# Attention's first heads inside the last projection, and a new order of the router and expert stages, in a one-core graph-attention and mixture-of-experts kernel

### What does this kernel compute?

```python
xn = layernorm(x)
q, k, v = xn @ wq.T + bq, xn @ wk.T + bk, xn @ wv.T + bv
q2, k2, v2 = q @ wiq.T + biq, k @ wik.T + bik, v @ wiv.T + biv   # split into 16 heads of 64
mask = -inf everywhere, softplus(edge_type_weights) at the edges, the diagonal always set
out = softmax(q2 @ k2.T / 8 + mask) @ v2                         # per head
x = x + out @ wo.T + bo
xf = layernorm(layernorm(x)) * ln_g + ln_b
top 2 of 8 experts by xf @ router_w, gates = softmax of the two logits
expert(z): h = clip((z@W1+b1) * silu(clip(z@W2+b2))); clip(h@Wo+bo)   # z = layernorm(xf) * eg + eb
x = x + sum of gate * expert(xf)
```

### What was edited?

The projections now run in the order k, q, v. The scores of heads 0 and 1 are placed on TensorE before and in the middle of the last half projection, their softmax on VectorE, ScalarE and GpSimd during it; scores and transposed probabilities get other PSUM banks, and a burst of 24 filler matmuls ahead of attention goes away. The scatter of the mask has four edge groups in flight instead of two. The residual's bias is loaded earlier and added tile by tile, and the constants are built before attention. The router multiplies the centred rows u = (x - mean) * ln_g and scales the small logits afterwards, instead of waiting for the finished layer norm; the last step of the second norm moves from VectorE to ScalarE. The first two experts' token lists are handed over one by one, VectorE takes half of the first expert's scaling, the columns for the later gathers are computed inside expert 0, and in each expert one weight split (`nxt[3]`) moves behind the hidden product. The core of the diff:

```diff
-WARM_UP = 24
-WIN = 2
+WIN = 4
...
-        NAMES = ["v1", "v2", "k1", "k2", "q1", "q2"]
+        NAMES = ["k1", "k2", "q1", "q2", "v1", "v2"]
...
 
         def banks(group):
+            if group == 11:
+                return [B[6], B[7], B[0]]
             return B[0:4] if group % 2 == 0 else B[4:8]
 
...
             sp.wait_ge(score_ready, NT * HEADS)
             for t in range(NT):
                 sp.dma_start(xres[:, t, :], xv[:, t, :]).then_inc(resid_in, 16)
-            for a, b in ((lngb, lng), (lnbb, lnb)):
+            for a, b in ((bob, bo), (lngb, lng), (lnbb, lnb)):
                 sp.dma_start(a, b.partition_broadcast(P)).then_inc(resid_in, 16)
-            sp.wait_ge(o_ready, HEADS)
-            sp.dma_start(bob, bo.partition_broadcast(P)).then_inc(resid_in, 16)
             sp.wait_ge(rows_in, 1)
+            for a, b in ((rws[:, :, :], rw), (lnbc, lnbc_in), (egb[:, 0, :, :], egc), (egb[:, 1, :, :], ebc)):
...
             pool.wait_ge(resid_in, 16 * 6)
+            add_bias(0)
+            pool.wait_ge(o_ready, HEADS)
+            pool.memset(brow_f[:, :], 0.0).then_inc(rows_in, 1)
+            for t in range(1, NT):
+                add_bias(t)
             for t in range(NT):
-                pool.tensor_tensor(xres[:, t, :], xres[:, t, :], bob, ALU.add).then_inc(resid_ready, 1)
-            for t in range(NT):
-
-                for n in range(2):
-                    pool.wait_ge(var_ready, 2 * t + n + 1)
-                    pool.tensor_tensor(fr[:, t, 4 + 2 * n:5 + 2 * n], fr[:, t, n:n + 1], halfneg, ALU.pow).then_inc(fr_ready, 1)
+                pool.wait_ge(var_ready, 2 * t + 1)
+                pool.tensor_tensor(fr[:, t, 4:5], fr[:, t, 0:1], halfneg, ALU.pow).then_inc(fr_ready, 1)
+                pool.wait_ge(var_ready, 2 * t + 2)
+                link(pool.tensor_tensor(fr[:, t, 6:7], fr[:, t, 1:2], halfneg, ALU.pow))
...
+                if i == 11:
+                    exps(0)
                 split_hi(2 * i + 2)
+                if i == 11:
+                    exps(1)
                 split_hi(2 * i + 3)
...
+                if t == NT - 1:
+                    split_hi(32)
+                act.wait_ge(fr_ready, 2 * t + 2)
+                act.activation(xf[:, t, :], xf[:, t, :], ACT.Identity, scale=fr[:, t, 6:7], bias=fr[:, t, 5:6]).then_inc(z_ready, 1)
+                for c in ((29, 30), (31,), ())[t]:
                     split_hi(c)
             act.wait_ge(gap_ready, 1)
...
                 for a in range(2):
+                    if e == 0 and a == 1:
+                        act.wait_ge(dve_scaled, 1)
+                        act.sem_inc(xg_scaled, 1)
+                        act.activation(xg_hi[:, par, 4:8, :].rearrange("p k n -> p (k n)"), xg[:, par, CW:D], ACT.Copy).then_inc(xg_hi_done, 1)
+                        continue
...
             for i in range(12):
+                if i == 11:
+                    dve.wait_ge(mask_in, 16)
+                    maxima(0)
+                    inverse(0, *FIRST_TILE)
+                    inverse(0, *OTHERS)
                 split_lo(2 * i + 2)
+                if i == 11:
+                    maxima(1)
+                    inverse(1, *FIRST_TILE)
+                    inverse(1, *OTHERS)
                 split_lo(2 * i + 3)
                 if i == 0:
                     edge_columns()
                 if 1 <= i < 5:
                     duplicates(i - 1)
                 evac(i)
...
+            def centre(t, h):
+
+                cut = slice(h * CW, (h + 1) * CW)
+                dve.scalar_tensor_tensor(out=u[:, cut], in0=xres[:, t, cut], scalar=fmv[:, t, 0:1], in1=lngb[:, cut],
+                                         op0=ALU.subtract, op1=ALU.mult).then_inc(u_ready, 1)
...
+                    link(dve.bn_stats(xstat[:, t, h, :], xres[:, t, cut]))
+                v, a, b = fmv[:, t, 1:2], fr[:, t, 2:3], fr[:, t, 0:1]
                 link(dve.bn_aggr(fmv[:, t, 0:2], xstat[:, t, :, :].rearrange("p a b -> p (a b)")))
 
-
+                if t:
+                    dve.wait_ge(xf_turned, 2 * t)
+                centre(t, 0)
                 link(dve.tensor_scalar(a, v, EPS, EPS, ALU.add, ALU.mult))
                 dve.tensor_tensor(b, a, v, ALU.add).then_inc(var_ready, 1)
-                link(dve.scalar_tensor_tensor(out=xf[:, t, :], in0=xres[:, t, :], scalar=mean, in1=lngb[:, :],
-                                              op0=ALU.subtract, op1=ALU.mult))
+                centre(t, 1)
+                if t == NT - 1:
+                    dve.wait_ge(bw_ready, 1)
+                    link(dve.tensor_copy(bw, B[2][:, NE:2 * NE]))
+                    for r in range(NT - 1):
+                        scale_logits(r)
+                dve.wait_ge(u_ready, 2 * t + 2)
                 dve.wait_ge(fr_ready, 2 * t + 1)
-                dve.scalar_tensor_tensor(out=xf[:, t, :], in0=xf[:, t, :], scalar=fr[:, t, 4:5], in1=lnbb[:, :],
-                                         op0=ALU.mult, op1=ALU.add).then_inc(xf_ready, 1)
-
-                dve.wait_ge(xf_ready, t + 1)
+                link(dve.scalar_tensor_tensor(out=xf[:, t, :], in0=u[:, :], scalar=fr[:, t, 4:5], in1=lnbb[:, :],
+                                              op0=ALU.mult, op1=ALU.add))
                 both_stats(xf[:, t, :], xstat[:, t, :, :], fmv[:, t, 2:4])
+                link(dve.tensor_scalar(fr[:, t, 3:4], fmv[:, t, 2:3], -1.0, None, ALU.mult))
                 dve.tensor_scalar(fr[:, t, 1:2], fmv[:, t, 3:4], EPS, None, ALU.add).then_inc(var_ready, 1)
-                if t > 0:
-                    split_lo(GNN_CHUNKS + t)
-                dve.wait_ge(fr_ready, 2 * t + 2)
-                dve.wait_ge(xf_turned, 2 * t + 2)
-                dve.tensor_scalar(xf[:, t, :], xf[:, t, :], fmv[:, t, 2:3], fr[:, t, 6:7], ALU.subtract, ALU.mult).then_inc(z_ready, 1)
-
+                if t == 0:
+                    dve.wait_ge(ffn_in, 16 * 10)
+                    link(dve.tensor_copy(brow[:, :], brow_f[:, :]))
+                    dve.tensor_tensor(brow[32:48, :], brow_f[32:48, :], f32(brow[32:48, :]), ALU.subtract).then_inc(rows_ready, 1)
+                elif t == 1:
+                    split_lo(GNN_CHUNKS + 1)
 
             order, first_row = r8[:, 10, :, :], r8[:, 11, :, :]
...
             dve.wait_ge(logits_ready, NT)
-            link(dve.tensor_copy(lg, B[0][:, 0:NT * NE].rearrange("p (t e) -> p t e", t=NT)))
...
+                if e < 2:
+                    dve.wait_ge(tok_summed, e + 1)
+                    dve.tensor_copy(slot_tok[:, e:e + 1], TOK_BANK[e][:, e:e + 1]).then_inc(tok_ready, 1)
...
+            for k in range(4, 8):
+                ins = dve.tensor_scalar(xg[:, 0, k * P:(k + 1) * P], B[6][:, (k % 4) * P:(k % 4 + 1) * P],
+                                        egb[:, 0, 0, k:k + 1], egb[:, 1, 0, k:k + 1], ALU.mult, ALU.add)
+            ins.then_inc(dve_scaled, 1)
             tokens_lo(0, 0)
...
                 if nxt[1]:
...
+                if e == 0:
+                    row_columns()
...
                 dve.wait_ge(chunk_used, up_chunks(e) + 2)
                 if e:
                     dve.wait_ge(h_ready, e)
                 dve.tensor_scalar(x2c[:, :], B[1], 20.0, -20.0, ALU.min, ALU.max).then_inc(x2_clipped, 1)
+                if e == 0:
+                    gate_columns()
                 if nxt[2]:
                     split_lo(nxt[2])
                 if e + 1 < NE:
                     tokens_lo(e + 1, (e + 1) % 2)
-                if nxt[3]:
-                    split_lo(nxt[3])
                 dve.wait_ge(silu_done, e + 1)
                 dve.wait_ge(chunk_used, up_chunks(e) + 4)
                 if e:
                     dve.wait_ge(h_turned, e)
                 link(dve.tensor_tensor(hh[:, :], B[0], sg[:, :], ALU.mult))
                 dve.tensor_scalar(hh[:, :], hh[:, :], 10000.0, -10000.0, ALU.min, ALU.max).then_inc(h_ready, 1)
-                for k in nxt[4:6]:
+                for k in nxt[3:6]:
                     if k:
...
+            def keep_busy(times):
 
                 for _ in range(times):
-                    pe.transpose(bank[:, 0:P], ident[:, :], ident[:, :])
+                    pe.matmul(B[1][:, 0:P], ident[:, :], ident[:, :], start=True, stop=True)
 
...
+                                    pe.wait_ge(group_evacuated, 11)
                                 tok = slice(t * P, (t + 1) * P)
                                 ins = three(banks(group)[t][:, :], (act_hi[:, k, tok], act_lo[:, k, tok]), weight(c, kk),
...
 
-            for i in range(12):
+            for i in range(11):
                 half(i)
-            pe.wait_ge(group_evacuated, 11)
-            keep_warm(B[0], WARM_UP)
+            scores(0)
+            half(11, (0,))
+            scores(1)
+            half(11, (1,))
+            scores(2)
...
             def router(t):
-                pe.wait_ge(xf_ready, t + 1)
+                if t == 0:
+                    pe.wait_ge(ffn_in, 16 * 10)
```

(139 more changed lines are left out.)

116 lines of the change are left out of this document (45 added, 71 removed).

### What does the profiler show before the change?

The page is one execution under the profiler, slowest core; times in us unless marked ns, Lnnn a source line. Parts: engine busy times, 40 slices in busy tenths (PEclk is TensorE's granted clock), DMA queues, the critical chain, the costliest instruction groups (busy, mean ns, idle before and its releaser), DMA issues.

```text
span 559.5 us, 6816 instructions
## 1 busy us (share of the span) xinstructions
PE 513.0 (92%) x2579; PEld 445.1 (80%) x2579; DVE 394.6 (71%) x643; ACT 282.3 (50%) x407; POOL 187.7 (34%) x161
## 2 busy tenths in 40 slices
PE   3899999999999999899999988459999999999994
PEld 3899889999999999788897766446776776776773
DVE  6657877843344344689886866875897897897995
ACT  3435223334224424688885004336778678678540
POOL 5000323533343330869886712231012022000362
PEclk9999999999999999699999969559999999999988
DMA  8369664234433424010015332386869889878453
GB/s 308 113 261 380 202 241 162 85 144 150 152 122 104 151 83 186 0 42 36 0 68 180 145 114 96 130 300 225 319 236 404 323 313 399 327 284 364 152 187 114
DMA packets 20930, 106.33 MB, mean 190 GB/s; under 512 B 4720, under 2 KB 5104, under 8 KB 11168
## 3 DMA queue, kind: packets, MB, share of 16 engines
q1 hardware_dynamic: 15328, 91.53, 43.6%
q0 software_dynamic: 3696, 7.96, 4.4%
q10 hardware_dynamic: 1872, 6.39, 3.3%
HBM read 98.96 MB, written 6.91 MB: 189 GB/s over the span
## 4 chain that ended last, share of the span: by engine, by line
PE 60%; DVE 19%; ACT 9%; issue 6%; POOL 5%; DMA 1%; ACTq 0%; DVEq 0%; POOLq 0%
PE ps L1098 53%; DVE lo L715 10%; ACT xg L632 3%; PE ps L1160 3%; ACT hi L547 2%; POOL xres L473 2%; PE ps L1201 2%; POOL pr L448 1%; DVE hh L1022 1%; ACT xg_hi L636 1%; DMA xg<-z_rows,slot_tok 1%; PE ps L1194 1%; DVE small L720 1%; ACT sg L641 1%; DVE x2c L1011 1%
## 5 line engine op out<-in xcount | busy, mean ns | idle before, releaser
L715 DVE TENSOR_TENSOR lo<-raw,hi 128x2048 fp32r<-128x2048 f32 x70 | 159.2, 2289 | 60.6 <-ACT hi L547 60.6
L547 ACT ACTIVATE hi<-raw 128x2048 fp32r<-128x2048 f32 x70 | 131.7, 1913 | 75.8 <-PE ps L1098 64.9
L438 POOL DMA_INDIRECT mask_rows<-colf,bits x48 | 56.0, 1167 | 134.7 <-DMA mask_rows<-colf,bits 82.8
L448 POOL TENSOR_SCALAR pr<-pr,small 128x384 f32<-128x384 f32 x48 | 58.9, 1247 | 29.3 <-DVE small L833 29.3
L1098 PE MATMUL ps<-xt_hi,hi 128*128 128x384 f32 x192 | 65.3, 340 | 2.2 <-DVE xt_lo L731 2.2
L1098 PE MATMUL ps<-xt_hi,lo 128*128 128x384 f32 x192 | 65.1, 339 | 0.0
L1098 PE MATMUL ps<-xt_lo,hi 128*128 128x384 f32 x192 | 65.1, 339 | 0.0
L1098 PE MATMUL ps<-hi,xg_hi 128*128 128x512 f32 x128 | 53.1, 415 | 1.5 <-DVE xg_lo L972 1.5
L1098 PE MATMUL ps<-lo,xg_hi 128*128 128x512 f32 x128 | 51.3, 401 | 0.0
L1098 PE MATMUL ps<-hi,xg_lo 128*128 128x512 f32 x128 | 51.2, 400 | 0.0
L1098 PE MATMUL ps<-t_hi,hi 128*128 128x384 f32 x128 | 43.0, 336 | 0.0
(11 more groups left out here) (205 smaller groups left out, 1062.0 us busy)
## 6 DMA issues: line engine op xcount, KB each, us to landing
raw<-in_wf SPq DMA_DIRECT2D x42, 1024.0 KB, 7.7
raw<-in_wg SPq DMA_DIRECT2D x28, 1024.0 KB, 5.6
xfb<-in_wf SPq DMA_DIRECT2D x6, 1024.0 KB, 7.8
src_i<-in_srcb ACTq DMA_DIRECT2D x4, 768.0 KB, 5.0
dst_i<-in_dstb ACTq DMA_DIRECT2D x4, 768.0 KB, 9.3
y_rows<-y SPq DMA_DIRECT2D x6, 512.0 KB, 3.0
xin<-in_x SPq DMA_DIRECT2D x3, 512.0 KB, 4.3
xres<-in_x SPq DMA_DIRECT2D x3, 512.0 KB, 4.2
```

The lines of the kernel that those rows point to most:

```text
L438: pool.indirect_dma_start(out=mbuf[:, :], out_offset=bass.IndirectOffsetOnAxis(ap=bits[:, 1, g:g + 1], axis=0), in_=colf[:, 5, g:g + 1], i ...
L448: pool.tensor_scalar(pr[:, h % 3, i, :], pr[:, h % 3, i, :], rinv[:, h % 3, i:i + 1], None, ALU.mult).then_inc(normalised, 1)
L547: act.activation(hi[SLOT[c]][:, :], raws[RAW[c]], ACT.Copy).then_inc(hi_done, 1)
L715: dve.tensor_tensor(lo[SLOT[c]][:, :], raws[RAW[c]], f32(hi[SLOT[c]][:, :]), ALU.subtract).then_inc(lo_done, 1)
```

### How long did it take before?

| what | value |
|---|---|
| time, median of 3 runs | 560.31 us (559.87 to 560.98) |
| the profiled execution's own time, and its span | 561.25 us, 559.5 us |
| busy share of the span: TensorE, VectorE, ScalarE, GpSimd | 92%, 71%, 50%, 34% |
| projections, 17 to 202 us: TensorE busy, granted clock | 185.00 of 185.00 us, 1.00 |
| start of attention, 218.60 to 249.50 us | 28.62 of 30.90 us, 0.83 |
| attention, 249.50 to 290.10 us | 40.60 of 40.60 us, 1.00 |
| output projection, 301.00 to 324.70 us, and 324.70 to 348.00 us | 20.96 of 23.70 us, 0.98; 22.91 of 23.30 us, 0.80 |
| router tail, 348.00 to 373.50 us | 10.48 of 25.50 us, 0.56 |
| first expert, 373.50 to 394.00 us | 19.18 of 20.50 us, 0.88 |
| experts, 394.00 to 520.00 us: TensorE, VectorE, ScalarE busy | 121.73, 107.56, 96.95 of 126.00 us, clock 1.00 |

### Faster or slower?

Faster: a run takes 3.3% less time than it did.

The changed kernel takes 541.77 us (538.78 to 546.12, four runs) against 560.56 us: a ratio of 0.967, 95% interval 0.959 to 0.976. The profiled execution took 539.02 us, its span is 537.0 us, 22.5 us less than before.

The account below looks back on a forecast made before the run. The prediction took TensorE to bound projections and attention without a gap, the time around that going into latency. Five savings, 7.5 + 2.7 + 4 + 2 + 7 = 23 us, gave 537 us, range 530 to 546 us.

Parts of the forecast that it names:

- Start of attention: From the projections' end to the heads' transposes: head 2 at about 232.6 us, head 12 at 277.6; about 7.5 us less.
- should stay full: TensorE's clock ahead of head 0's transposes, 0.83 there before, was to stay full; no separate gain was given.
- Output projection: Residual's bias: with tile 0 added early, TensorE no longer idles 2.7 us there; 2.7 us less.
- the cause that I named: In the output projection, VectorE could not start on the first tile before three additions ended at 318.2 us.
- Router tail and first expert: Logits skip GpSimd's power and full norm, stored rows limit the gather: about 4 us; first expert's second half sooner: about 2.
- Experts: Loop of VectorE and ScalarE, 21.15 us, loses the hidden product's 1.1 us: about 1 us for each of seven, 7 us.
- the new bound: In the expert loop, TensorE's own 20.2 us was to become the bound once the weight split moved.
- The way to the other side: VectorE's wider duplicate search and new steps stall TensorE a few us per projection, expert loop not shorter: about 563 us.

### Why was the prediction right in its sum and wrong in two of its steps?

The forecast was 537 us, 530 to 546; the kernel took 541.77 us against 560.56 us. It gained because TensorE waits less for the other engines in four places, and because in two of them the half clock behind the wait is shorter or gone. The traces give the shares: 7.6 us in the experts, 6.6 us up to the end of attention, 4.8 us in the output projection, 2.9 us in the router tail. Three groups of edits were put back: with one weight split again ahead of each expert's hidden product the kernel took 547.2 us, with the preparation of the output projection back behind attention 549.9 us, with the first two heads behind the projections 549.3 us, against 540.1 us for the changed kernel run again. These losses add to more than the gain, so they are not shares of it. The router tail's edits and the wider scatter of the mask were not put back alone.

- **Start of attention**, forecast 7.5 us less, measured 6.6 us. Head 2's transposes were forecast at 232.6 us and came at 233.64 us; the forecast's own places of head 12, 277.6 instead of 285.62 us, differ by 8.0 us and not 7.5 us. TensorE left the projections 5.0 us later than before (last matmul at 223.27 instead of 218.28 us), not 3.3 us. I wrote that the clock "should stay full" without giving it a price, and its price was the larger part: before, TensorE waited 1.8 us ahead of head 0's transposes, and from there to about 238 us it ran at half clock, its nine transposes in 2.1 us instead of 1.2 us. Filling that wait with 16 useless transposes in the kernel before brought head 4 3.75 us earlier and the kernel from 560.6 to 557.8 us. The overlap itself brought head 0 only 2.0 us earlier, since the two heads' scores and the evacuation of v still stand before it. The Trainium skill, page "TensorE: Matmul & The Clock Gate", part 1, says that idleness throttles the array to half rate and activity releases it; the trace agrees, with 2.18 and 1.20 us for the same nine transposes.
- **Output projection**, forecast 2.7 us less, since tile 0 is added early; measured 4.8 us. TensorE's idle time ahead of the first router transposes, 2.75 us, did go, but the cause that I named was not needed for it, so that step failed: with the bias loaded and added late, and nothing else put back, TensorE waited 0.2 us there and the kernel took 539.2 us. With the constants, the bias and the copies of the experts' bias rows all back behind attention, it took 549.9 us, and TensorE waited 3.2 us. I took the last wait in the chain, the additions, for the cause; ahead of it stood 5.5 us of GpSimd's other work (301.07 to 306.56 us), and VectorE copied beside the additions. Also mis-sized: behind the 2.75 us of idle time before came half clock, at 0.80 between 324.7 and 348.0 us. From its first to its last matmul the stage took 40.7 us at a clock of 1.00 (late bias), 42.3 us at 0.96 and 43.8 us at 0.92 (two profiles of the changed kernel) and, with the idle time back, 50.0 us at 0.86, so by the second profile the gain of this stage would be 3.3 us and not 4.8 us.
- **Router tail and first expert**, forecast 4 and 2 us, measured 2.9 and 1.1 us (first matmul to hidden product, 15.3 to 14.3 us). That the store of the rows becomes the limit was right: GpSimd waited 5.7 us for it ahead of the gather.
- **Experts**, forecast about 1 us for each of seven, measured 1.09 us (21.15 to 20.06 us) in the regular period, and 6.5 us in all, since the step from the first expert to the second did not shorten. 7.0 us of the kernel's time came back with that one split. The mechanism was right, the new bound was not: I expected TensorE, at 20.2 us. The period is still the chain through VectorE and ScalarE without the hidden product; TensorE is busy 19.1 of 20.0 us (424 to 444 us) and waits up to 0.90 us for a weight split.
- **The way to the other side**, a wider search for duplicates that stalls the projections, did come, and small: TensorE waited 0.6 us at 61 us for an evacuation behind it. With four edge groups in flight the mask's load was issued at 172.5 us instead of 207.6 us, well ahead of the first softmax.

In the profiled execution the stages lost 22.5 us, against 23 us in the forecast's sum. That the two are so near is partly luck: the output projection gave 2.1 us more than forecast, and the start of attention, the router tail, the first expert and the experts gave 0.9, 1.1, 0.9 and 0.5 us less. That execution took 539.0 us; the way from there to 541.77 us is the spread of the changed kernel itself: its times run from 538.2 to 546.1 us, those of the kernel before from 559.0 to 561.7 us. Two profiles of it, 2.4 us apart, differ in stretches of half clock at the first projection and in the output projection. What the runs near 545 us did differently stays open.

### What carries over to other kernels?

A wait on TensorE is priced with what its clock loses behind it, here 3.75 us for a wait of 1.8 us (behind one of 0.84 us ahead of the same transposes in the changed kernel the clock stayed at 1.00), so look at the granted clock after each gap and try fillers in the gap first. The last wait in the chain is not the cause while earlier work on the same engine would take its place: put back one piece and then the group, as here the bias alone cost nothing and the whole preparation 8 to 10 us. In a loop over engines with fixed orders, look for what stands in the chain of one period without being needed for the next: moving one 2.3 us split behind a 1.1 us product took that product out of it, at the same busy times.

### What did the runs show of the hardware that was not expected?

- The same program comes to full clock at another time from run to run: in the first projection the matmuls took 0.52 us each up to 20.4 us in one profile of the changed kernel and up to 22.7 us in another, and 0.34 us behind that. The granted-clock column shows 1.00 and 0.67 for 17 to 26 us, so it misses the first of the two stretches; the lengths of the matmuls show it. The Trainium skill, on the same page and part, calls the ramp variable from run to run; these two profiles agree.
- The same wait can be followed by either clock: 0.98 us ahead of a tile's router products was followed by 0.65 between 330 and 334 us in the changed kernel, and by 1.00 with the bias added late.
- Two forms of one 128 by 128 float32 product differ by two: 24 transposes took 2.78 us, 24 plain matmuls with the identity, recorded as 48, 5.52 us.
- GpSimd's addition of one 128 by 1024 tile took 2.4 us with VectorE mostly idle (at 295.06 us in the changed kernel) and 3.9 us on average with VectorE's copies of the bias rows beside most of the time (11.6 us for three, with the preparation put back); the copies took 1.2 and 2.3 us beside one-column operations of GpSimd and 2.9 and 4.4 us beside the additions. The Trainium skill, "SBUF — State Buffer", section "Who interferes with whom", has the two engines share one pair of ports; both sides of these pairs of numbers are longer together, as that would have it.
